# A graph network on one core: the adjacency build starts earlier, and the node work is spread over its batches

**Profile.** How to read it: one execution, slowest core, us unless ns; L and a number is a source line. 1 busy time by engine, 2 the same in 40 slices (tenths; PEclk the granted TensorE clock), 3 DMA queues, 4 the chain that set the end, 5 groups by cost and what they waited for, 6 DMA issues and landing times.

```text
span 1056.5 us, 17669 instructions
## 1 busy us (share of the span) xinstructions
PE 917.3 (87%) x7259; PEld 606.7 (57%) x7259; DVE 598.0 (57%) x1568; ACT 403.9 (38%) x897; POOL 69.5 (7%) x91
## 2 busy tenths in 40 slices
PE   2358999999999999999999998768995788899997
PEld 1346766866855557675665664637544444456555
DVE  5789999996938933562221282726442554525311
ACT  0888999982661001553020040725204412221200
POOL 4000000000000000000000004140022300020000
PEclk9989999999899999999999999898998699999999
DMA  5010000007910010002000007653023200141002
GB/s 162 5 28 2 2 1 2 2 2 300 402 77 1 1 36 27 1 40 85 1 1 1 1 1 236 202 163 115 1 78 89 78 1 2 32 186 65 2 1 63
DMA packets 39471, 65.86 MB, mean 62 GB/s; under 512 B 3620, under 2 KB 27405, under 8 KB 38868
## 3 DMA queue, kind: packets, MB, share of 16 engines
q1 hardware_dynamic: 34318, 45.14, 12.3%
q0 software_dynamic: 4176, 17.86, 5.2%
q10 hardware_dynamic: 886, 1.61, 0.5%
HBM read 28.29 MB, written 36.31 MB: 61 GB/s over the span
## 4 chain that ended last, share of the span: by engine, by line
PE 58%; DVE 27%; ACT 4%; DMA 4%; issue 3%; another core or an unknown queue 3%; POOL 0%; ACTq 0%; DVEq 0%; SPq 0%; POOLq 0%
PE psum L3104 25%; DVE region L1068 7%; PE psum L2598 6%; DVE region L1061 6%; PE psum L2486 6%; PE psum L2827 3%; PE psum L2563 2%; PE psum L2391 2%; DVE region L1666 2%; PE psum L2929 2%; DMA half_table<-region 2%; PE psum L2416 1%; PE psum L3051 1%; DVE region L1387 1%
## 5 line engine op out<-in xcount | busy, mean ns | idle before, releaser
L3104 PE MATMUL psum<-adj,region 128*128 128x448 fp8e4 (+1 forms) x1200 | 202.6, 329 | 1.1 <-DVE region L1905 1.0
L3104 PEld LDWEIGHTS psum<-adj,region 128*128 128x128 f16 x1200 | 116.5, 98 | 81.0 <-DVE region L1905 1.7
L2416 PE MATMUL psum<-region 128*128 128x200 bf16 (+2 forms) x1176 | 111.0, 229 | 27.4 <-DVE region L1068 19.1
L2416 PEld LDWEIGHTS psum<-region 128*128 128x128 bf16 x1176 | 93.3, 99 | 61.7 <-DVE region L1068 33.5
L1666 DVE CAST region<-psum 128x512 fp8e4<-128x512 f32 (+2 forms) x87 | 47.6, 599 | 83.8 <-PE psum L2920 44.3
L2391 PE MATMUL psum<-adj,region 128*128 128x448 fp8e4 x350 | 92.1, 356 | 0.0
L2057 ACT ACTIVATE adj<-psum 128x400 fp8e4<-128x400 f32 x196 | 86.3, 519 | 14.8 <-PE psum L2420 14.2
L1068 DVE TENSOR_TENSOR region<-iota_key,region 128x1200 bf16<-128x1200 bf16 x147 | 91.7, 682 | 0.0
L1061 DVE TENSOR_TENSOR region<-iota_lo,region 128x3072 bf16<-128x3072 bf16 x49 | 86.0, 1755 | 4.9 <-PE psum L2420 4.8
L2215 ACT ACTIVATE region<-psum 128x512 fp8e4<-128x512 f32 (+6 forms) x111 | 62.0, 600 | 67.9 <-PE psum L3086 21.2
L1933 DVE SCALAR_TENSOR_TENSOR region<-psum,unfit,region 128x448 f32<-128x448 f32 (+3 forms) x34 | 20.1, 622 | 109.6 <-PE psum L3104 97.4
(11 more groups left out here) (371 smaller groups left out, 1302.1 us busy)
## 6 DMA issues: line engine op xcount, KB each, us to landing
both_table<-adj SPq DMA_DIRECT2D x1, 10000.0 KB, 28.7
adj_table<-adj SPq DMA_DIRECT2D x1, 10000.0 KB, 54.8
region<-dk_dram SPq DMA_DIRECT2D x2, 1568.0 KB, 6.1
adj_table<-region SPq DMA_DIRECT2D x1, 2704.0 KB, 9.1
half_table<-region SPq DMA_DIRECT2D x2, 832.0 KB, 5.3
xs_dram<-nodebuf SPq DMA_DIRECT2D x1, 1600.0 KB, 5.2
nodebuf<-xs_dram SPq DMA_DIRECT2D x1, 1600.0 KB
half_table<-region SPq DMA_DIRECT2D x2, 768.0 KB, 5.6
```

The costliest lines, as they stand in the source:

```text
L2416: pe.matmul(psum[:, q % BUILD_BANKS, i * KEYS + k0:i * KEYS + k1], hot_lo[:, r, c, j, :, i], hot_key[:, r, c, j, k0:k1, i], start=(n == 0) ...
L3104: last = pe.matmul(psum[:, b if b < BLOCKS else LAST_BANK, 0:width], here[:, t, k, :], rows, start=(t == 0 and k == 0), stop=(t == n_src - ...
```

**Old kernel.**

| what | us |
|---|---|
| median of 3 runs (lowest, highest) | 1060.0 (1058.36, 1060.62) |
| profiled execution, its own time | 1058.25 |
| span of its profile | 1056.5 |
| busy PE, DVE, ACT | 917.3, 598.0, 403.9 |
| granted TensorE clock, mean | 0.966 |

**Reference program.**

```python
def _priv_conv(h, src, dst, n, Wl, bl, Wr, scale):
    xn = _l2norm(h)
    agg = segment_sum(xn[src], dst, num_segments=n)
    out = _l2norm(agg) * norm(h) * scale
    return _l2norm(out @ Wl + bl + h @ Wr)

edge_index = stack([src, dst])              # self loops are added inside the first network
h = maximum(_layernorm(x), 0.0)
x = x + network0(h, edge_index)             # two _priv_conv, relu between
h = maximum(_layernorm(x), 0.0)
x = x + unet(h, edge_index)                 # nine graph convolutions, three poolings
return x
```

**Change tried.** ScalarE rectifies the nodes in pieces between the copies of the edge keys, and frees the banks right after the last of these. The squares come after pair 3, the scaling in three pieces after pairs 11, 13 and 15, the high halves after pair 17. Each eviction takes two banks. The seven groups of node turns on TensorE, and their evictions, come at pairs 24, 28, ..., 48, all through bank 7. The norms on VectorE come before batch 3 and the low halves before batch 7 (before: ahead of batch 0 and before batch 3). The fp8 checks 0 to 6 come at pairs 37, 41, ..., 61, the others where they were, every 8 pairs.

```diff
-SPLIT_BATCH = 3
+NORM_BATCH, SPLIT_BATCH = 3, 7
-CHECK_LAG = 4
+CHECK_AT = tuple(max(2 * BATCH_PAIRS * (n + 1) + 3, 37 + 4 * n) for n in range(CHECKS))
+        RECTIFIED = (0, 6, 9, 11, 12)
+        SQUARED_AT = 2
+        SCALED_AT, SCALED = (10, 12, 14), ((0, 13), (13, 19), (19, TILES))
+        HIGH_AT = 16
+        H0_AT = tuple(24 + 4 * g for g in range(len(GROUPS4)))
 # VectorE
+            def node_norms():
+                dve.wait_ge(h0_squared, 1)
+                step(nc.vector.tensor_reduce(ss, tiles(parts[:, 0:PAD]), AX.X, ALU.add))
+                inverse_norms(unit, norm0, ss)
+                nc.vector.tensor_scalar(unit, unit, UNIT_SCALE, None, ALU.mult).then_inc(scaled0, 1)
             dve.wait_ge(consts_ready, 11)
             for g in range(GROUPS):
                 edge_keys(g)
-            dve.wait_ge(h0_squared, 1)
-            step(nc.vector.tensor_reduce(ss, tiles(region3[:, 0:PAD]), AX.X, ALU.add))
-            inverse_norms(unit, norm0, ss)
-            nc.vector.tensor_scalar(unit, unit, UNIT_SCALE, None, ALU.mult).then_inc(scaled0, 1)
...
                 if b >= 2:
                     dve.wait_ge(pair_done, (b - 1) * BATCH_PAIRS)
+                if b == NORM_BATCH:
+                    node_norms()
 # ScalarE
             for g in range(GROUPS):
+                rectify(*RECTIFIED[g:g + 2])
                 keep_edges(g)
-            for g, (t0, n) in enumerate(GROUPS4):
-                act.wait_ge(h0_turned, g + 1)
-                nc.scalar.activation(h0t[:, t0 * P:(t0 + n) * P], psum[:, 4 + g % 3, 0:n * P], ACT.Copy).then_inc(h0t_ready, 1)
-            act.wait_ge(scaled0, 1)
-            scale_nodes(0, TILES)
-            act.wait_ge(scaled0, 2)
-            nc.scalar.activation(parts0[:, :, 0, :], tiles(region3[:, PAD:2 * PAD]), ACT.Copy).then_inc(hi0_ready, 1)
-            act.sem_inc(bank_free, BUILD_BANKS)
+            act.sem_inc(bank_free, BUILD_BANKS)
+            rectify(RECTIFIED[GROUPS], TILES)
...
-            for q in range(PAIRS):
-                act.wait_ge(pair_done, q + 1)
-                nc.scalar.activation(adj_dests[:, :, 2 * WIN * q:2 * WIN * (q + 1)],
-                                     psum[:, q % BUILD_BANKS, 0:2 * KEYS].rearrange("p (j t) -> p t j", t=TILES),
-                                     ACT.Copy, scale=COUNT, saturate=False).then_inc(bank_free, 1)
+            for q0 in range(0, PAIRS, 2):
+                bank = q0 % BUILD_BANKS
+                act.wait_ge(pair_done, q0 + 2)
+                nc.scalar.activation(adj_dests[:, :, 2 * WIN * q0:2 * WIN * (q0 + 2)].rearrange("p t (b j) -> p t b j", b=2),
+                                     psum[:, bank:bank + 2, 0:2 * KEYS].rearrange("p b (j t) -> p t b j", t=TILES),
+                                     ACT.Copy, scale=COUNT, saturate=False).then_inc(bank_free, 2)
+                if q0 == SQUARED_AT:
+                    square_nodes()
+                if q0 in SCALED_AT:
+                    if q0 == SCALED_AT[0]:
+                        act.wait_ge(scaled0, 1)
+                    scale_nodes(*SCALED[SCALED_AT.index(q0)])
+                if q0 == HIGH_AT:
+                    high_halves()
+                if q0 in H0_AT:
+                    keep_h0(H0_AT.index(q0))
...
+                    if q in CHECK_AT:
+                        count_excess(CHECK_AT.index(q))
 # TensorE: turn_h0(g) holds the loop body that stood ahead of the pairs, now through bank 7
                 last.then_inc(pair_done, 1)
+                if q in H0_AT:
+                    turn_h0(H0_AT.index(q))
```

More of the change, by code:

```diff
@@ L1997, in _, with rectify, square_nodes @@
             act.wait_ge(centered, 1)
[L1998 to L2003, removed]
+            def rectify(t0, t1):
+                for t in range(t0, t1):
+                    x = tiles(nodebuf[:])[:, t, :]
+                    last = nc.scalar.activation(x, x, ACT.Relu, bias=tiny[:, 0, t:t + 1], scale=tiny[:, 1, t:t + 1])
+                if t1 == TILES:
+                    last.then_inc(h0_ready, 1)
+            def square_nodes():
+                act.wait_ge(h0_ready, 1)
+                nc.scalar.activation(parts[:, 0:PAD], nodebuf[:], ACT.Square).then_inc(h0_squared, 1)
             def scale_nodes(t0, t1):
@@ L2008, in scale_nodes @@
                     last = nc.scalar.activation(tiles(region3[:, PAD:2 * PAD])[:, t, :], tiles(nodebuf[:])[:, t, :], ACT.Copy, scale=tiny[:, 4, t:t + 1])
-                last.then_inc(scaled0, 1)
+                if t1 == TILES:
+                    last.then_inc(scaled0, 1)
             def keep_edges(g):
@@ L2020, in _, with keep_h0, high_halves @@
             for g in range(GROUPS):
+                rectify(*RECTIFIED[g:g + 2])
                 keep_edges(g)
-            for g, (t0, n) in enumerate(GROUPS4):
+            act.sem_inc(bank_free, BUILD_BANKS)
+            rectify(RECTIFIED[GROUPS], TILES)
+            def keep_h0(g):
+                t0, n = GROUPS4[g]
                 act.wait_ge(h0_turned, g + 1)
-                nc.scalar.activation(h0t[:, t0 * P:(t0 + n) * P], psum[:, 4 + g % 3, 0:n * P], ACT.Copy).then_inc(h0t_ready, 1)
-            act.wait_ge(scaled0, 1)
-            scale_nodes(0, TILES)
-            act.wait_ge(scaled0, 2)
-            nc.scalar.activation(parts0[:, :, 0, :], tiles(region3[:, PAD:2 * PAD]), ACT.Copy).then_inc(hi0_ready, 1)
-            act.sem_inc(bank_free, BUILD_BANKS)
+                nc.scalar.activation(h0t[:, t0 * P:(t0 + n) * P], psum[:, 7, 0:n * P], ACT.Copy).then_inc(h0t_ready, 1)
+            def high_halves():
+                act.wait_ge(scaled0, 2)
+                nc.scalar.activation(parts0[:, :, 0, :], tiles(region3[:, PAD:2 * PAD]), ACT.Copy).then_inc(hi0_ready, 1)
             adj_dests = adj[:, :].rearrange("p (t n) -> p t n", t=TILES)
@@ L2053, in sum_squares @@
                 nc.scalar.activation(squares[:, c0:c1], agg0t[:, c0:c1], ACT.Square).then_inc(sq_ready, 1)
-            for q in range(PAIRS):
-                act.wait_ge(pair_done, q + 1)
-                nc.scalar.activation(adj_dests[:, :, 2 * WIN * q:2 * WIN * (q + 1)],
-                                     psum[:, q % BUILD_BANKS, 0:2 * KEYS].rearrange("p (j t) -> p t j", t=TILES),
-                                     ACT.Copy, scale=COUNT, saturate=False).then_inc(bank_free, 1)
[L2060 to L2068, removed]
+            checks = 0
+            for q0 in range(0, PAIRS, 2):
[14 more added lines that the diff above has]
+                    keep_h0(H0_AT.index(q0))
+                for q in range(q0, q0 + 2):
+                    b, at = divmod(q - 2 * BATCH_PAIRS * BLOCK_BATCHES - FIRST_SUMS, BATCH_PAIRS * BLOCK_BATCHES)
+                    if b >= 0 and at == 0:
+                        first_sums(b)
+                    if b >= 0 and at == 1:
+                        sum_squares(b)
+                    if q in CHECK_AT:
+                        count_excess(CHECK_AT.index(q))
+                        checks = CHECK_AT.index(q) + 1
             for n in range(checks, CHECKS):
@@ L2370, in _, with turn_h0 @@
             pe.transpose(psum[:, 7, 0:V_ROWS], vec_rows, ident[0:V_ROWS, 0:V_ROWS]).then_inc(vec_turned, 1)
[L2371 to L2374, removed]
+            def turn_h0(g):
+                t0, n = GROUPS4[g]
+                if g == 0:
+                    pe.wait_ge(h0_ready, 1)
+                if g > 0:
+                    pe.wait_ge(h0t_ready, g)
                 for t in range(t0, t0 + n):
-                    last = pe.transpose(psum[:, 4 + g % 3, (t - t0) * P:(t - t0 + 1) * P], nodebuf[:, t * P:(t + 1) * P], ident[:])
+                    last = pe.transpose(psum[:, 7, (t - t0) * P:(t - t0 + 1) * P], nodebuf[:, t * P:(t + 1) * P], ident[:])
                 last.then_inc(h0_turned, 1)
-            pe.wait_ge(h0t_ready, len(GROUPS4))
             block_pairs = BATCH_PAIRS * BLOCK_BATCHES
@@ L2432, in _ @@
                         norm.then_inc(norm_ready, 1)
+            pe.wait_ge(h0t_ready, len(GROUPS4))
             first_sums(BLOCKS - 2, sums - (BLOCKS - 2) * 2 * TILES, 2 * TILES)
```

**Outcome.** The kernel needs nearly the same time, 0.25% more.

The changed kernel takes 1061.55 us (median of 22 runs, 1057.05 to 1063.7) against 1058.9 us for the kernel before (22 runs): ratio 1.0025, 95% interval 1.0017 to 1.0033. It is slower by about 2.7 us. The profiled execution took 1061.42 us with a span of 1059.7 us, 3.2 us more than the span before.

A forecast was written before the change was run, and what follows sets the result against it. VectorE was taken as the bound; its 6.8 us lead would be spent waiting for ScalarE, batch 20 starting near 126.3 us against 125.7 us. The sum was +0.6 us, yet the forecast was 1059.5 us, between 1054.5 and 1063.5 us.

The forecast's parts named there:

- The head start: VectorE's build: batches start near 40.6 us instead of 48.9 us; without a new wait VectorE is done about 6.8 us earlier.
- ScalarE's packed stretch: ScalarE, pair 37 to the eviction of pair 69: 17 double evictions, eight checks and other copies take 38.8 us, to 125.0 us.
- The wait that I named beside it: VectorE before batch 20: its lead is spent as a wait of 6.9 us, after which it keeps its old pace.
- The time of pair 37: On ScalarE, where the checks begin to come once per batch: pair 37 was put at about 86 us.
- My sum: Whole kernel: batch 20 near 126.3 us instead of 125.7 us, tail unchanged, so +0.6 us, error two or three.
- the lower clock: TensorE reaches the first sums at the lower clock, pairs come late, kernel about 1064 us; no chance of its own given.
- Double evictions: ScalarE's evictions: one bank about 0.40 us in a row, a double one about 0.73 us back to back.
- possible gains in packing: ScalarE's checks and double evictions: if they pack better or cost less than reckoned, part of VectorE's lead stays; no size given.
- the tail: The kernel after batch 20: unchanged, VectorE going on at its old pace.

**Why the prediction was wrong.**

The prediction was 1059.5 us, beside the 1060.0 us known for the kernel before: no change, with a lean to faster. The kernel was slower, 1061.55 against 1058.9 us.

**Main cause.** The changed kernel puts seven of ScalarE's fp8 checks, 2.95 us each, one per batch from pair 37 on, where they came once per two batches. From there to batch 20 ScalarE is busy without a gap (35.97 of 36 us). In all five kernels that were run with this packing it takes 37.8 to 39.5 us from the first of these checks to batch 20. VectorE, which was busy for all of those 36 us before, waits 9.4 us in twelve batches, more than the 6.2 us of head start that it came with. With the checks back on their old schedule and the rest of the change kept, the kernel took 1055.03 us (ratio to the kernel before 0.9961), the waits shrank from 9.4 to 3.4 us and batch 20 started 6.5 us earlier. With the packed checks alone put into the kernel before, it took 1065.2 us (ratio 1.0062) and batch 20 started 5.8 us later.

**The head start: right.** I expected the first batch at 40.6 us instead of 48.9 us, and 6.8 us of lead once the norms have moved in among the batches. The first batch started at 40.69 us; the lead at batch 8 was 6.2 us (78.26 against 84.42 us). Of the missing 0.6 us, 0.4 us are two short waits for ScalarE, ahead of the norms (0.23 us) and of the low halves (0.17 us).

**ScalarE's packed stretch: right in kind and size.** I had 38.8 us from the eviction of pair 37 to the end of that of pair 69; it took 38.7 us, 88.73 us to about 127.4 us. The wait that I named beside it, 6.9 us, doesn't follow from my own terms: 6.8 us of lead and a batch 20 that is 0.6 us late make 7.4 us. The trace has 9.4 us. The Trainium skill, in "TensorE: Matmul & The Clock Gate", section "Architectural detail", says that ScalarE takes its queue strictly in order. The trace agrees: evictions that TensorE waits for stand behind a check of 2.95 us, and none passes it.

**The time of pair 37: the step that failed.** My sum let ScalarE's stretch of 38.8 us end at 125.0 us, so it had pairs 36 and 37 evicted from about 86.2 us on. They were from 88.73 us on, 2.5 us later, and as the stretch kept its length, batch 20 came 2.6 us later than my 126.3 us. That is the difference between my sum (+0.6 us) and the trace (+3.3 us at batch 20). It has three parts. 0.6 us of lead was missing at batch 8 already. The other two lie between the start of batch 8 and the eviction of pair 37. That took 10.47 us in the changed kernel (78.26 to 88.73 us), 9.28 us with filler matmuls that kept TensorE's clock up (78.18 to 87.46 us), and 8.46 us in the kernel before with the packed checks alone (84.38 us to this line):

```profile
92.84 0.50 ACT L2057 ACTIVATE adj<-psum 128x400 fp8e4<-128x400 f32 x1 [0.31 <-PE psum L2419]
```

So about 1.2 us is TensorE's clock. It was at 0.50 (1.2 GHz) from about 73.5 us to 83.8 us, and the pairs of batch 7, pair 32 and two turns ran at half speed just as the first sums were due. Two gaps in TensorE's work lie around the fall: 2.41 us ahead of it, when TensorE waited for evictions that stood behind ScalarE's high halves, and 3.21 us behind it, when VectorE did the low halves. The fillers closed the first and cut the second to 1.13 us, so they don't tell which gap counts. With them batch 20 started 1.28 us earlier, in one trace of each kernel; the timed medians hardly differ (1061.19 against 1061.55 us). I had named the lower clock as the way to a slower end, but as a rival and not as a term of the sum. The Trainium skill says in the same page, Part 1, that the half-rate clock is the default state and that activity releases it; the trace agrees in so far as the fillers turned 0.50 into 1.00 between 76 and 80 us.

The remaining 0.8 us were only read from the traces, not isolated: most likely the node turns beside the sums, which I had left out of TensorE's account. Two of them, 0.47 us each at full clock, come before pair 37. At full clock one pair with its two sums takes TensorE 0.82 us, a batch 3.28 us; with a turn that is more than VectorE's 3.44 us, and batches 10, 11 and 12 each started 3.7 to 4.0 us after the one before. The run with the turns moved ahead of the sums could not show their price cleanly, since it brought a new round of waits, partly at the lower clock, and took 1068.51 us.

**Double evictions: neutral.** I counted 0.40 us a pair for single and 0.73 us for two. My rows don't quite give that: 2.59 us for six is 0.43 us, and from 0.40 us the slope to the check gives 0.76 us. Measured in a row they take 0.38 us each and 0.715 us for two, so this slip cost the sum little, and the double one has to wait for its second pair. With single evictions put back the changed kernel took 1061.39 us, ratio to the kernel before 1.0022 against 1.0025. That part of the change neither gained nor cost.

**The number and the chances.** My sum was +0.6 us, and I still put the time below the one before and faster above slower, for possible gains in packing that no row bore out. What the sum left at nothing, TensorE's clock and turns, could only add. The measured change, slower by 0.25%, had a chance of 0.24. That the tail keeps its pace was right: the last batch started 3.3 us later than before, as batch 20 did.

**What to carry to other kernels.**

When work is moved off the path into a loop, add up each engine by stretch and not over the loop: ScalarE had slack with the checks spread out (busy 32.18 of 36 us), and none in the 39 us in which deferred work was caught up. A lead is lost where the engine with the least slack gets its backlog; if deferred work must be caught up, spread it or do it in an idle stretch that lies before (ScalarE stood idle for 5.0 us just ahead of the eviction of pairs 28 and 29). And a buffer that delays work only for its place, as the scrap output of the checks did here, is worth another address: that address, and the old schedule that it allowed, turned a loss of 0.25% into a gain of 0.39%.

**What was not expected of the hardware.**

An eviction of two banks in one instruction saves little here: 0.715 us for 800 elements per partition against 2 x 0.38 us for 400, so only 0.05 us per instruction dropped when they run back to back.

The granted clock fell in the changed kernel at about 73.5 us, while TensorE was working, 1.3 us after a gap of 2.41 us. With single evictions the gap at that place was 1.79 us; there the clock held 1.00 and fell only between 77 and 78 us, inside the next gap, of 4.21 us. The kernel before had such a fall too, inside a gap of 4.93 us, but it was back at 1.00 by 74 us, long before its first sums.

Nor does the share of busy time order the cases. The kernel before stood at 1.00 from 76 to 84 us with only 2.05 and 1.90 of 4 us busy, in short gaps between batches. With the turns moved ahead of the sums it stood at 0.50 from 72 to 80 us with 3.28 of 4 us busy, though the same work also takes longer there. What decides is left open; no run here separates the length of the gaps from their place and from the share of busy time.
